# Tanh attention with keys added ahead of one wide tanh, 1024-query blocks at both ends, and a new order of work

**Trace summary.** How to read it: one execution, slowest core, us unless ns; L and a number is a source line. 1 busy time by engine, 2 the same in 40 slices (tenths; PEclk the granted TensorE clock), 3 DMA queues, 4 the chain that set the end, 5 groups by cost and what they waited for, 6 DMA issues and landing times. The chain is left out here.

```text
span 5558.8 us, 116112 instructions
## 1 busy us (share of the span) xinstructions
PE 4966.9 (89%) x50839; PEld 1449.1 (26%) x50839; DVE 2669.8 (48%) x3559; ACT 4878.4 (88%) x4187; POOL 2022.1 (36%) x1643
## 2 busy tenths in 40 slices
PE   6999988999999989999999979999999986666747
PEld 2222222222222232222222232222222231111113
DVE  8864456543445476543545476543545471000142
ACT  0129989999999989999999989999999989999960
POOL 1466521126555511125555511125555521111110
PEclk8999989999999989999999989999999988888887
DMA  0000000000000010000000010000000010000028
GB/s 31 13 17 9 13 31 1 1 9 9 15 11 17 9 54 1 2 9 9 15 11 17 9 54 1 2 9 9 15 11 17 9 58 1 1 1 1 6 108 298
DMA packets 39592, 126.84 MB, mean 23 GB/s; under 512 B 4464, under 2 KB 5424, under 8 KB 31984
## 3 DMA queue, kind: packets, MB, share of 16 engines
q1 hardware_dynamic: 38272, 119.03, 6.3%
q10 hardware_dynamic: 816, 0.39, 0.0%
HBM read 89.85 MB, written 29.56 MB: 21 GB/s over the span
## 5 line engine op out<-in xcount | busy, mean ns | idle before, releaser
L899 ACT ACTIVATE tanh_slots<-query_part,key_part 128x2048 f32<-128x2048 f32 (+41 forms) x3072 | 4149.3, 1429 | 93.4 <-PE ps L971 92.6
L971 PE MATMUL ps<-tanh_slots,packed 128*32 128x512 f32 (+2 forms) x18432 | 2078.1, 588 | 339.2 <-ACT tanh_slots L899 299.9
L853 POOL TENSOR_TENSOR context_and_exp_sums<-context_and_exp_sums,exp_scores 128x512 f32<-128x512 f32 (+3 forms) x544 | 642.3, 1202 | 1825.0 <-ACT exp_scores L911 1394.7
L971 PEld LDWEIGHTS ps<-tanh_slots,packed 128*32 128x32 f32 x18432 | 571.0, 114 | 1737.4 <-issue 966.0
L1360 DVE TENSOR_REDUCE row_max_parts<-ps 128x1 f32<-128x1024 f32 x512 | 608.1, 1220 | 349.0 <-PE ps L956 332.5
L1384 DVE TENSOR_TENSOR _tokens_second_and_probs<-ps,e_and_minus_max 128x1024 f32<-128x1024 f32 x342 | 417.9, 1222 | 695.7 <-PE ps L956 393.1
L1220 DVE TENSOR_TENSOR context_and_exp_sums<-context_and_exp_sums,ps 128x512 f32<-128x512 f32 (+3 forms) x544 | 340.8, 636 | 741.5 <-PE ps L947 741.2
L947 PE MATMUL ps<-_tokens_second_and_probs,asm_tokens 128*32 128x512 f32 x5472 | 650.5, 596 | 0.9 <-ACT _tokens_second_and_probs L916 0.9
L867 POOL TENSOR_TENSOR conv_prob_sums<-conv_prob_sums,_tokens_second_and_probs 128x512 f32<-128x512 f32 x320 | 413.3, 1291 | 653.1 <-ACT _tokens_second_and_probs L916 650.9
L916 ACT ACTIVATE _tokens_second_and_probs<-_tokens_second_and_probs 128x1024 f32<-128x1024 f32 x342 | 360.1, 1053 | 281.4 <-DVE _tokens_second_and_probs L1384 280.3
L956 PE MATMUL ps<-e_and_minus_max,e_twice 64*32 64x512 f32 x8192 | 526.7, 600 | 67.8 <-DVE row_max_parts L1360 59.6
(11 more groups left out here) (165 smaller groups left out, 2614.6 us busy)
## 6 DMA issues: line engine op xcount, KB each, us to landing
y_scratch<-residual_chunks SPq DMA_DIRECT2D x64, 256.0 KB, 2.0
tanh_slots<-in_wg SPq DMA_DIRECT2D x16, 1024.0 KB, 11.1
residual_chunks<-y_scratch SPq DMA_DIRECT2D x63, 256.0 KB, 2.7
residual_chunks<-in_x SPq DMA_DIRECT2D x32, 256.0 KB, 2.7
e_and_minus_max<-p_scratch SPq DMA_DIRECT2D x32, 256.0 KB, 3.3
query_part<-in_x SPq DMA_DIRECT2D x4, 1024.0 KB, 4.9
normed_tokens_first<-in_x SPq DMA_DIRECT2D x4, 1024.0 KB, 7.0
p_scratch<-e_twice SPq DMA_DIRECT2D x4, 1024.0 KB, 6.8
```

The costliest lines, as they stand in the source:

```text
L853: pool.tensor_tensor(dst, dst, src, ALU.add).then_inc(s_ds, 1)
L899: nc.scalar.activation(S[:, 4 * (R % 2) + k, q:SUP], F[:, SUP * blk.s + q:SUP * blk.s + SUP], ACT.Tanh, bias=keypart(blk.b, kg, kg + 1)).t ...
L971: last = mm(PS[32 * k:32 * k + 32, t, off:CHUNK], w2k[:, g, :], S[:, 4 * (R % 2) + k, CHUNK * t + off:CHUNK * t + CHUNK], start=(g == 0), ...
```

**Old kernel.**

| | before |
|---|---|
| median of 3 runs | 5564.12 us (5562.87 to 5567.81) |
| profiled execution | 5560.79 us, span 5558.8 us |
| TensorE busy | 4966.9 us (89%) |
| ScalarE busy | 4878.4 us (88%) |
| VectorE busy | 2669.8 us (48%) |
| GpSimd busy | 2022.1 us (36%) |
| tanh on ScalarE | 4149.3 us in 3072 instructions |
| exponential of the scores on ScalarE | 302.1 us in 576 instructions |
| products of the tanh with w2 on TensorE | 2078.1 us in 18432 matmuls |

**Computes.**

```python
# layer 0: e1, e2 (64 channels) and asm (128) are 1x1 convolutions with PReLU of _gn(x)
score = jax.nn.softmax(jnp.einsum('nci,ncj->nij', e1, e2), axis=2)
x = x + jnp.einsum('nij,ncj->nci', score, asm)
# layer 1, attention: t is the tokens of x, x here is _ln_t(t), A = 16
f = jnp.einsum('bih,ha->bia', x, W1[:h])
g = jnp.einsum('bjh,ha->bja', x, W1[h:])
t_ = jnp.tanh(f[:, :, None, :] + g[:, None, :, :] + b1)
scores = jnp.einsum('bija,a->bij', t_, w2[:, 0]) + b2[0]
e = jnp.exp(scores) * strictly_lower_triangle
t = t + jnp.einsum('bij,bjh->bih', e / (e.sum(-1) + 1e-10), x)
# layer 1, experts: gate over tokens, top 8 tokens of each of 64 experts pooled,
# two products with a gelu between, results added back to the chosen tokens
```

**Modification.** Blocks get a width of their own: all 2048 queries, or one half of 1024. The diagonal blocks whose first query lies in the second 1024 (eight in each half batch) are narrow blocks. In these, and in the whole last half batch, VectorE and GpSimd first add the key part to the query part of four units (VectorE two or three of them, GpSimd the rest) and write the sums to the tanh slots; ScalarE then takes the tanh of all four in one instruction, in place. The first and the last half batch are run as 1024-query blocks, all keys of the lower part before those of the upper part; a part needs only its own chunks to be finished. Three quarters of the first batch's row maxima use one pair of banks rather than two. Exponentials, contexts and their sums are taken for 1024 queries at a time, with two buffers of 1024 rather than three of 512. The scheduler gets new ranks and latencies. L4, L5, Ea and Ev are issued as 32-column tiles, and L5 has four tiles of two terms instead of one of eight.

```diff
+WIDE = 1024
...
-NEB = 3
+NEB = 2
...
+def halved(b, s):
+    return (b, s) in ((0, 0), (BATCH - 1, 1))
...
+        self.added = (b, s) == (BATCH - 1, 1) or self.rel >= SBLK // 2
+        self.base = 0 if h is None else WIDE * h
+        self.end = SUP if h is None else WIDE * h + WIDE
+        self.hs = [0, 1] if h is None else [h]
+        self.pair, self.earlier, self.before, self.opens = {}, {}, {}, {}
+
+    def lo(self, g=0):
+        return max(self.base, BLK * self.rel + (8 * g if self.added else 0))
 
     def start(self, k, g):
-        return max(0, 8 * (16 * self.jb + 4 * k + g) - SUP * self.s)
-
-
-def key_order(s):
-    return list(range(SBLK * (s + 1)))
+        return max(self.base, BLK * self.rel + 32 * k + 8 * g)
+
+    def ts(self, g=0):
+        return list(range(self.lo(g) // CHUNK, self.end // CHUNK))
+
+    def part(self, h):
+        return max(self.lo(), WIDE * h), WIDE * h + WIDE
+
+    def bank(self, t):
+        return 2 * self.pair[t // 2] + t % 2
+
+    def diag(self, h):
+        return self.rel >= 0 and WIDE * h <= BLK * self.rel < WIDE * h + WIDE
...
+            kinds = [(jb, None if jb < SBLK * s + SBLK // 2 else 1) for jb in range(SBLK * s + SBLK)]
+            if halved(b, s):
+                kinds = [(jb, 0) for jb in range(SBLK * s + SBLK // 2)] + [(jb, 1) for jb in range(SBLK * s + SBLK)]
+            for jb, h in kinds:
+                x = Block(len(out), b, s, jb, h)
+                x.hs = [k for k in x.hs if x.lo() < WIDE * k + WIDE]
+                if h is None:
+                    x.pair = {k: k for k in x.hs}
+                elif (b, s, h) == (0, 0, 0):
+                    x.pair = {0: 0}
+                else:
+                    x.pair, turn = {h: turn}, 1 - turn
...
+        self.vunits = 2 + r % 2
...
+def all_rounds(blocks):
+    out, at, used = [], 0, {}
+    for x in blocks:
+        for g in range(4):
+            R = Round(len(out), x, g)
+            R.slot, R.side = at // 2, at % 2
+            for i in range(2 if x.h is None else 1):
+                q = (at + i) % 4
+                if q in used and used[q] not in R.before:
+                    R.before.append(used[q])
+                used[q] = R.r
+            at = (at + (2 if x.h is None else 1)) % 4
+            out.append(R)
...
-    HOP = 0.12
-    TILED = {"TR": 1, "C": 1, "PV": 1, "F2a": 1, "FAa": 1, "QK": 2, "M": 2}
-    DRAIN = 0.16
+    HOP = 0.16
+    TILED = {"TR": 1, "C": 1, "PV": 1, "F2a": 1, "FAa": 1, "L4": 1, "L5": 1, "Ea": 1, "Ev": 1, "QK": 2, "M": 2}
+    DRAIN = 0.2
+    RANK = {("DVE", "A"): 2, ("DVE", "F1"): -5.5, ("DVE", "F2a"): 1, ("DVE", "F2b"): 6, ("DVE", "FAa"): 7.5,
+            ("DVE", "FAd"): 7, ("DVE", "L4"): 3.5, ("DVE", "M"): 8, ("DVE", "SM"): 0.5, ("DVE", "g1"): 4.5,
+            ("DVE", "g3"): 1.5, ("DVE", "g7"): 11, ("PE", "M"): 2.5, ("PE", "M1"): 2, ("PE", "PV"): 7.5, ("PE", "TR"): 2.5,
+            ("PE", "g1"): 2}
+    KEEP = 0.0
...
+def max_ahead(b, m):
+
+    return 2 if b or m < NPAIR // 4 else 1
+
+
 def max_banks(b, m):
 
-    return (4 + 2 * (m % 2)) if b else 2 * (m % 2)
+    if b:
+        return 4 + 2 * (m % 2)
+    return 2 * (m % 2) if m < NPAIR // 4 else 2
...
+        def add_keys(eng, R, units):
+
+            x, c = R.x, R.cols()
+            for k in units:
+                kg = 16 * x.jb + 4 * k + R.g
+                yield eng(S[:, UNITS * R.slot + k, c], F[:, SUP * x.s + x.lo(R.g):SUP * x.s + x.end], keypart(x.b, kg, kg + 1))
...
+            def A(r):
+                R = rounds[r]
+                slots_free(pool, R)
+                inputs_ready(pool, R.x)
+                for last in add_keys(lambda y, z, key: pool.tensor_scalar(y, z, 1.0, key, ALU.mult, ALU.add), R, range(R.vunits, UNITS)):
+                    pass
+                last.then_inc(s_ap, 1)
...
-            def T(R, k):
-                blk, g = blocks[R // 4], R % 4
-                if k == 0 and R >= 2:
-                    act.wait_ge(s_tr, at["tr", (R - 2, PER - 1)])
-                if blk.first and g == 0 and k == 0:
-
-                    act.wait_ge(s_wf, at["wf", ("L5", blk.b, PER * blk.s + PER - 1)])
-                q = blk.start(k, g)
-                kg = 16 * blk.jb + 4 * k + g
-                nc.scalar.activation(S[:, 4 * (R % 2) + k, q:SUP], F[:, SUP * blk.s + q:SUP * blk.s + SUP], ACT.Tanh,
-                                     bias=keypart(blk.b, kg, kg + 1)).then_inc(s_th, 1)
-
-            def E(n, t):
-                blk, e = blocks[n], o.es[n, t]
-                off = blk.off(t)
-                act.wait_ge(s_tr, at["tr", (4 * n + 3, t)])
+            def T(r, k):
+                R = rounds[r]
+                x, c = R.x, R.cols()
+                if not x.added:
+                    if k == 0:
+                        slots_free(act, R)
+                        inputs_ready(act, x)
+                    kg, q = 16 * x.jb + 4 * k + R.g, x.start(k, R.g)
+                    nc.scalar.activation(S[:, UNITS * R.slot + k, c.stop - (x.end - q):c.stop], F[:, SUP * x.s + q:SUP * x.s + x.end],
+                                         ACT.Tanh, bias=keypart(x.b, kg, kg + 1)).then_inc(s_th, 1)
+                else:
+                    act.wait_ge(s_av, at["av", r])
+                    act.wait_ge(s_ap, at["ap", r])
+                    z = S[:, UNITS * R.slot:UNITS * R.slot + UNITS, c]
+                    nc.scalar.activation(z, z, ACT.Tanh).then_inc(s_th, 1)
+
+            def E(n, h):
+                x, e = blocks[n], o.es[n, h]
+                act.wait_ge(s_tr, at["tr", (4 * n + 3, 2 * h + 1)])
                 if e >= NEB:
 
                     old = es[e - NEB]
                     act.wait_ge(s_cx, at["c", old])
                     act.wait_ge(s_ds, at["ds", old])
-                nc.scalar.activation(EB[:, e % NEB, off:CHUNK], PS[:, t, off:CHUNK], ACT.Exp).then_inc(s_ex, 1)
+                nc.scalar.activation(exps(x, h), scores(x, h), ACT.Exp).then_inc(s_ex, 1)
...
+                if g == 0 and x.n < 24:
+
+                    pe.wait_ge(s_mxd, NPAIR if x.pair[h] else NPAIR // 4)
...
-                mm(y, pk("w1a"), XC[:, :], start=True, stop=True).then_inc(s_ww, 1)
+                columns(y, pk("w1a"), XC[:, :]).then_inc(s_ww, 1)
...
-                for r in range(KEYS):
-                    last = mm(y[:, 0:CHUNK // KEYS], w1b[:, r, :], XC[:, r:CHUNK:KEYS], start=(r == 0), stop=(r == KEYS - 1))
+                for i in range(2):
+                    for j in range(4):
+                        last = mm(y[32 * j:32 * j + 32, 0:CHUNK // KEYS], w1b[:, i, :], XC[:, 2 * j + i:CHUNK:KEYS], start=(i == 0),
+                                  stop=(i == 1), skip_group_check=True)
...
+                for last in add_keys(lambda y, z, key: v.tensor_scalar(y, z, key, None, ALU.add), R, range(R.vunits)):
+                    pass
+                last.then_inc(s_av, 1)
```

More of the change, by code:

```diff
@@ new lines, in all_blocks, with __init__, cols, last_tanh @@
+    return out
+class Round:
+    def __init__(self, r, x, g):
+        self.r, self.x, self.g, self.before = r, x, g, []
+        self.slot = self.side = 0
+        self.vunits = 2 + r % 2
+    def cols(self):
+        a = WIDE * self.side - self.x.base
+        return slice(a + self.x.lo(self.g), a + self.x.end)
+def last_tanh(R):
+    return R.r, 0 if R.x.added else UNITS - 1
+def all_rounds(blocks):
[11 more added lines that the diff above has]
+            out.append(R)
@@ L216, in plan @@
     blocks = all_blocks()
+    rounds = all_rounds(blocks)
     uses = ln_uses()
@@ L219, in plan @@
     ends = {(x.b, x.s): x.n for x in blocks}
-    es = [(x.n, t) for x in blocks for t in x.ts]
+    es = [(x.n, h) for x in blocks for h in x.hs]
+    LATE = 0.0
     def t_end(b, s):
-        return ("ACT", "T", 4 * ends[b, s] + 3, 3) if b >= 0 else None
+        return ("ACT", "T") + last_tanh(rounds[4 * ends[b, s] + 3]) if b >= 0 else None
     def c_end(b, s):
[L226 to L230, removed]
@@ L233, in plan, with last_of @@
[L233 to L236, removed]
+        if b < 0:
+            return []
+        return [("PE", "C", x.n, h) for x in blocks if (x.b, x.s) == (b, s) for h in x.hs][-8:]
+    def last_of(b, s, t):
+        return [(x.n, t // 2) for x in blocks if (x.b, x.s) == (b, s) and t in x.ts()][-1]
+    prior_t = prior_tr = prior_e = None
+    for R in rounds:
+        x, g, r = R.x, R.g, R.r
+        free = [("PE", "TR", q, PER - 1 if rounds[q].x.h != 0 else 1) for q in R.before]
+        if not x.added:
@@ L250, in plan @@
[L250 to L274, removed]
+                if k == 0:
+                    behind += free + [("DVE", "L5", x.b, PER * x.s + x.end // CHUNK - 1)]
@@ new lines, in plan @@
+        for t in x.ts(g):
+            w = CHUNK * t + CHUNK - max(CHUNK * t, x.lo(g))
+            behind = [prior_t, prior_tr]
+            if g == 0 and x.earlier[t // 2] is not None:
+                behind.append(("DVE", "C") + x.earlier[t // 2])
+            if g == 0 and x.n < 24:
```

(84 more changed lines are left out.)

179 lines of the change are left out of this document (96 added, 83 removed).

**Outcome.** Slower: a run takes 0.67% more time than it did.

The changed kernel takes 5604.11 us (median, 5600.53 to 5608.48) against 5565.97 us for the kernel before beside it: a ratio of 1.0067, with a 95% interval of 1.0050 to 1.0085. The forecast was 5380 us.

What follows compares the result with a forecast made beforehand. ScalarE and TensorE together bound the kernel once tanh begins, TensorE is full before it, and ScalarE alone bounds the last half batch; gains of 95, 50 and 40 us take 5564 to about 5380 us, range 5290 to 5480.

Steps and rivals of the forecast that it cites:

- one tanh for four units: In 224 rounds of the narrow diagonal blocks, one instruction for four saves ScalarE 0.44 us each, about 95 us.
- closing TensorE's gaps: In the head and middle, TensorE's idle time, 63 us in each 1390 us, shrinks: 95 us, about 25 a batch.
- the last half batch: At the end: 50 us where ScalarE alone bounds, 40 us because its first 1024 queries need two of four chunks.
- ScalarE's saving: Over the whole kernel, ScalarE's work falls by about 145 us.
- The rival that the prediction named: Adds reach ScalarE late: 0.7 us wait in each of 448 added rounds, 315 us, about 5700 us; chance of slower 0.06.
- The early first tanh: In the first half batch, tanh begins some 180 us earlier, on two chunks; pays only by closing TensorE's idle time.
- The paired exponentials: Exponentials on ScalarE taken in pairs save some 0.1 us in each of 270 pairs, 30 us.

**Why the prediction was wrong.**

It said that one tanh for four units would save ScalarE some 140 us, that the head and middle would gain 95 us by closing TensorE's gaps and the last half batch 90 us, and that adds arriving late was the unlikely way to a slower kernel. The size of ScalarE's saving was about right (145 us forecast in all, 4878.4 to 4716.4 us measured, 162 us). What failed was the step that left VectorE out of the sum: the forecast counted ScalarE's work and TensorE's gaps and put the adds at nothing. The adds need an engine that the first attention needs as well, and TensorE's gaps did not close: in the 1390 us window of the middle they grew from 63 to 112 us. The rival that the prediction named, adds that reach ScalarE late, was the right direction and only part of the way. It had each of the 448 wide tanh instructions wait 0.7 us for its adds, 315 us in all; ScalarE idled 57 us ahead of them, 0.13 us each. The rest of the 202 us by which ScalarE's idle time grew stands ahead of other work: the exponentials of the scores (54 us more), the softmax of the first attention (44), the other tanh instructions (26) and the exponentials of the gate (19).

**The main cause: keys added in the narrow blocks fill VectorE.** The narrow blocks are the eight diagonal blocks of each half batch with at most 1024 queries. Two kernels that differ only in them, one with keys added ahead of one wide tanh and one with four tanh instructions that take the key part as bias, took 5614 us and 5478 us (the last half batch in 2048-query blocks in both): 136 us lost, where the forecast had a gain. In the narrow blocks of batch 1's second half VectorE was busy 105 of 106 us, 75 us of that with adds. Only 15 softmax steps of the next batch's first attention (subtract the row maximum, 1.2 us each) found room there, against 21 in 105 us without adds. The next half batch of tanh needs the chunks that these steps lead to. Ahead of batch 3 ScalarE was therefore busy 11 of 35 us, with exponentials of the softmax, one by one as VectorE brought them; then the tanh began. With four tanh instructions and no adds ScalarE worked through the same change of batch with no wait (35.00 of 35 us). Over the whole kernel ScalarE's idle time ahead of the softmax exponentials was 413 us with adds and 312 us without; ahead of the wide tanh it was 46 us. The stretches without a tanh between half batches add up to 135 us with adds and 52 us without; 16 us more lie after the last tanh (198 against 182 us), 46 us more in the blocks ahead of the narrow ones, and the narrow blocks themselves gained 9 us in sum (757 against 766 us).

**That the adds do it, and not ScalarE's saving being worthless,** is shown by a kernel whose wide tanh stood over old data with the adds left out: 5431 us, 183 us faster than with adds. Its narrow blocks took 617 us in sum rather than 757 (81 us rather than 106 in batch 1's second half), while the stretches between half batches were 135 us in both. So the wide tanh by itself shortens the narrow blocks from 766 to 617 us and lengthens the stretches behind them, and the adds take back all but 9 us of what it gives in the blocks. The load of the adds on GpSimd is not the cause: with all the adds on VectorE, GpSimd's busy time in those blocks fell from 93 to 67 us, the adds' busy time on VectorE rose from 567 to 651 us in the whole kernel and the time from 5614 to 5700 us. The granted TensorE clock in those blocks was 0.97 of full with adds and 1.00 without, but TensorE was busy only 91 of 106 us, so it was not what held these blocks up. The order of work was planned anew for each of these kernels, and one order that differed only in the length assumed for an add took 39 us more (5653 against 5614 us). How much of the 136 us is the adds' own load and how much the order planned around them was not taken apart.

**The price of an add was never read.** The prediction took none, though the kernel before has a near relative of it, 16 instructions of 1024 columns from SBUF to SBUF with two values for each partition, at 0.81 us each, all with GpSimd idle:

```profile
L1332 DVE TENSOR_SCALAR query_part<-query_part,small 128x1024 f32<-128x1024 f32 x8 | 6.1, 810 | 2.8 <-POOL small L880 2.8
L1332 DVE TENSOR_SCALAR normed_tokens_first<-normed_tokens_first,small 128x1024 f32<-128x1024 f32 x8 | 6.1, 807 | 0.0
```

By the column, the 80 adds of 564 columns on the mean in a half batch's narrow blocks would be about 36 us by that price, an estimate, on top of the 67 us in 116 that VectorE already worked there: little room even before the price rises. In the changed kernel a 1024-column add takes 736 ns on the mean while GpSimd is idle (65 of them) and 1469 ns while GpSimd is busy for nine tenths of its length or more (243 of them); in the last half batch, from 4600 to 5200 us, the mean is 1232 ns. The Trainium skill (SBUF — State Buffer, "Who interferes with whom") says that VectorE in a two-port mode, which this kind of operation can enter, and GpSimd take a shared pair of ports in turn, each for a whole instruction. The doubling here, 1469 against 736 ns, agrees with that; which of the two waited in each case was not separated. Sharing the adds out to GpSimd thus makes each dearer, and taking them back makes too many of them.

**The last half batch** was forecast to gain 90 us: 50 from fewer instructions on ScalarE, 40 from starting on two chunks. With it put back to 2048-query blocks, keys added in its narrow blocks only, the kernel took 5614.3 us instead of 5604.1, so that it brought 10 to 14 us. The half then lasted 803 us, against 805 us in the changed form and 828 us in the kernel before. ScalarE no longer bounds the changed form: it works 248 of 278 us where it had 277.6, while VectorE works 267 us, where it had 22. Two chunks do let it start earlier, 2 us rather than 19 us after the half before, and that is about what it is worth.

**The early first tanh** came at 288 us instead of 437 us, 149 us earlier where the forecast had 180. The prediction warned that TensorE is full there, and counted on the early tanh to close TensorE's gaps later. In fact the second half of batch 0 began at 808 us rather than 791: TensorE was busy 136.03 of 139 us between 278 and 417 us, as before (136.74), and the rest of the first attention came later; that the tanh products put ahead of it are the reason is argued, not shown. Without adds, a kernel with this part took 5478 us and one with the first half batch in 2048-query blocks 5460 us: it costs 15 to 18 us.

**The new priorities** (the scheduler's ranks and latencies) had no term in the forecast. Without adds they cost 40 us (5460 against 5420 us); in the whole changed kernel they make no difference (5604 against 5608 us).

**The paired exponentials** (1024 queries at a time) were forecast to save 30 us of ScalarE. The exponentials fell from 302.1 to 277.5 us, 25 us. But a kernel with the pairs and the small products (four kinds of small product as 32-column tiles) and nothing else of the change took 5420 us, 143 us less than before; the small products alone brought 17 us of it. For ScalarE most of the gain is waiting and not work: ScalarE's tanh instructions wait 22.5 us in sum where they waited 93.4, and a batch of 1256 us takes 1213. The narrow blocks took 863 us in sum in the kernel before, 865 us with the small products alone and 773 us with the pairs too, so most of the gain lies there. TensorE was full in those of batch 1's second half before (114 of 116 us), and its busy time in that batch fell by 50 us, from 1195 to 1144 us. That pairing lets TensorE free the tanh slots sooner is one reading and not shown; the fixed order changes with the pairs too, and the two were not run apart.

The parts, each by the difference of two ratios times 5564 us: small products -17, pairs -126, new priorities +40, first half batch +15, adds in narrow blocks +139, last half batch -14. They are the steps of one chain of kernels, so they sum to the whole, +37 us. The order of this list matters: priorities were taken off without adds, where they cost 40 us, while in the whole kernel they made no difference. The kernel that held the first two parts alone was 2.6% faster than the one before.

**What to carry to other kernels.**

Moving work from a bounding engine to one that is half idle on average needs the receiver's load in the same stretch, and its other customers there: VectorE had 48% of the span, yet its work feeds the next stage just where the adds were put. Price the new instruction with the neighbour engine running, not alone. And where a change has several parts, run each alone: here the pairs gained 2.3% and the adds lost 2.5%.

**What was not expected of the hardware.**

The cost of a 1024-column add of a per-partition scalar on VectorE, SBUF to SBUF: 736 ns with GpSimd idle, 1469 ns with GpSimd busy for nine tenths of its length or more. Other VectorE instructions in the same traces, reading PSUM, barely move: the 1024-column subtraction of the row maxima takes 1220 and 1214 ns, the 1024-column row maximum 1219 and 1220 ns, with GpSimd idle and busy.
